# Releasing gathered k and v rows by exact counts, and other uses of the PSUM banks, in a graph attention kernel

**Trace summary.** The page is one execution under the profiler, slowest core; times in us unless marked ns, Lnnn a source line. Parts: engine busy times, 40 slices in busy tenths (PEclk is TensorE's granted clock), DMA queues, the critical chain, the costliest instruction groups (busy, mean ns, idle before and its releaser), DMA issues. The chain is left out here.

```text
span 3167.8 us, 46485 instructions
## 1 busy us (share of the span) xinstructions
PE 2532.1 (80%) x9912; PEld 1863.5 (59%) x9912; DVE 2165.3 (68%) x3472; ACT 1170.4 (37%) x4350; POOL 1646.0 (52%) x1559
## 2 busy tenths in 40 slices
PE   1888777774988879977878669788785999599998
PEld 1766444442865557754545358556564767477776
DVE  5775778788966766657878888676474454566665
ACT  0554566664000021136666600000353322155554
POOL 0111767777677731146776777777132443255555
PEclk8999888887999989988888779999897999899999
DMA  2666777876677776667777757777432332251110
GB/s 101 243 233 239 238 234 246 248 231 193 190 215 223 216 235 217 198 215 240 241 242 239 226 153 214 218 222 221 157 133 93 115 111 93 102 163 41 40 45 34
DMA packets 244223, 574.89 MB, mean 181 GB/s; under 512 B 32642, under 2 KB 70894, under 8 KB 242834
## 3 DMA queue, kind: packets, MB, share of 16 engines
q0 software_dynamic: 100160, 328.28, 35.2%
q1 hardware_dynamic: 126546, 212.27, 19.7%
q10 hardware_dynamic: 17280, 31.63, 2.7%
HBM read 465.00 MB, written 107.06 MB: 181 GB/s over the span
## 5 line engine op out<-in xcount | busy, mean ns | idle before, releaser
L1319 POOL DMA_INDIRECT edge_ring<-v_rows,edges_src x626 | 616.0, 984 | 238.9 <-issue 128.2
L1319 POOL DMA_INDIRECT edge_ring<-k_rows,edges_src x626 | 591.8, 945 | 276.3 <-issue 128.2
L1628 PE MATMUL edge_psA<-layer_q_space 128*128 128x256 f32 (+1 forms) x2656 | 634.2, 392 | 107.7 <-DVE layer_q_space L1452 100.0
L1628 PEld LDWEIGHTS edge_psA<-layer_q_space 128*128 128x128 f32 x2656 | 493.2, 191 | 248.5 <-issue 180.9
L1452 DVE TENSOR_TENSOR layer_q_space<-edge_ring,edge_psQ 128x512 f32<-128x512 f32 x664 | 429.5, 683 | 175.4 <-SPq L1260 145.7
L1375 DVE TENSOR_TENSOR edge_ring<-edge_psQ,edge_ring 128x512 f32<-128x512 f32 x532 | 346.9, 683 | 131.9 <-ACT edge_ring L1464 64.4
L1464 ACT ACTIVATE edge_ring<-edge_ring 128x64 f32<-128x64 f32 x1328 | 320.0, 242 | 312.7 <-DVE edge_ring L1375 312.7
L1581 PE MATMUL edge_psQ<-layer_q_space,edge_hotT 128*128 x1064 | 363.8, 476 | 62.2 <-ACT edge_hotT L1489 36.1
L108 PE MATMUL proj_psP<-proj_w,proj_xT 128*128 128x512 f32 x1440 | 355.5, 404 | 12.5 <-DVE proj_xT L859 4.0
L1581 PEld LDWEIGHTS edge_psQ<-layer_q_space,edge_hotT 128*128 128x128 f32 x1064 | 237.7, 231 | 156.5 <-issue 103.9
L108 PEld LDWEIGHTS proj_psP<-proj_w,proj_xT 128*128 128x128 f32 x1440 | 271.6, 192 | 79.7 <-issue 9.1
(11 more groups left out here) (303 smaller groups left out, 3605.2 us busy)
## 6 DMA issues: line engine op xcount, KB each, us to landing
v_xT<-proj_xT SPq DMA_DIRECT2D x40, 512.0 KB, 4.8
edge_x_halves<-v_xT SPq DMA_DIRECT2D x80, 256.0 KB, 4.8
agg_rows<-layer_q_space ACTq DMA_DIRECT2D x40, 260.0 KB, 3.9
base_rows<-proj_enc SPq DMA_DIRECT2D x40, 256.0 KB, 2.1
k_rows<-proj_out ACTq DMA_DIRECT2D x40, 256.0 KB, 3.9
v_rows<-edge_ring ACTq DMA_DIRECT2D x40, 256.0 KB, 4.0
edge_ring<-k_rows,edges_src POOLq DMA_INDIRECT x626, 3.8
edge_ring<-v_rows,edges_src POOLq DMA_INDIRECT x626, 3.7
```

The source lines that it names most:

```text
L1319: pool.indirect_dma_start(ring[:, buffer[n], :], None, rows, bass.IndirectOffsetOnAxis(ap=T["src"][:, t:t + 1], axis=0)).then_inc(landed[b ...
L1628: last = pe.matmul(psA[:, bass.ds(d % 2, 1), e, 0:hi - lo].rearrange("p o w -> p (o w)"), hot[:, s % R, :], wv[:, s % R, lo:hi], start=Fal ...
```

**Old kernel.**

| | us |
|---|---|
| median of 3 runs | 3170.1 (3169.5 to 3174.96) |
| profiled execution, time | 3169.63 |
| profiled execution, span | 3167.8 |
| TensorE busy | 2532.1 (80%) |
| VectorE busy | 2165.3 (68%) |
| GpSimd busy | 1646.0 (52%) |
| ScalarE busy | 1170.4 (37%) |

**Task.**

```python
for l in range(L):                      # L = 2, H = 8 heads of D = 64
    q = (x @ Wq[l] + bq[l]).reshape(N, H, D)
    k = (x @ Wk[l] + bk[l]).reshape(N, H, D)
    v = (x @ Wv[l] + bv[l]).reshape(N, H, D)
    a = (q[dst] * k[src]).sum(-1) * scale
    amax = jax.ops.segment_max(a, dst, num_segments=N)
    ...
    e = jnp.exp(a - amax[dst])
    denom = jax.ops.segment_sum(e, dst, num_segments=N)
    alpha = e / (denom[dst] + 1e-16)
    agg = jax.ops.segment_sum(alpha[:, :, None] * v[src], dst, num_segments=N).reshape(N, C)
    x = agg + (x @ Ws[l] + bs[l]) + enc
```

**Modification.** While the edges are indexed, a third matrix product gives for every edge tile the number of slots up to its last one (`slots_of`). SyncE loads these counts four at a time, waits until the tile's last slot has been used, and counts `k_released` or `v_released` up; GpSimd waits on those. The projection of v gets two banks that take turns, the spread rows one instead of two, and the matmul that spreads a row is issued after the wait for the batch's one-hot matrix. v's projection begins one batch later, and its weights are loaded after the third arrival. In both projection stages the three products rotate through four banks.

```diff
+                c.then(vec.tensor_scalar(opened[:], slot[0:NT, :], begins[:, 2:3], None, ALU.is_ge))
...
+                c.then(vec.tensor_tensor(past[:], slot[:], pst[0][:, 0:SLOTS], ALU.subtract))
...
+                c.then(vec.tensor_scalar(T["slots_of"], past[96:P, :], 1.0, float(USED), ALU.add, ALU.min))
...
+                pe.matmul(pst[0][:, 0:SLOTS], step_up[:], opened[:], start=True, stop=True).then_inc(stepped, 1)
...
-        psP = [m.ps(f"psP{i}", [P, C]) for i in range(3)]
+        psP = [m.ps(f"psP{i}", [P, C]) for i in range(4)]
...
-                        if i:
-
-                            pe.wait_ge(ready, i * 3 + j - 2)
-                        else:
+                        if i * 3 + j >= 4:
+
+                            pe.wait_ge(ready, i * 3 + j - 3)
+                        if i == 0:
...
+def last_slots(nc, engine, T, block, n):
+
+    return nc.values_load_multi_w_load_instructions(T["slots_of"][0:1, bass.ds(block, n)], engines=[engine.engine],
+                                                    min_val=1, max_val=USED)[1]
...
-        V_AT = [3 + i * 10 // 3 for i in range(NT)]
+        V_AT = [4 + i * 10 // 3 for i in range(NT)]
...
-        psV = psA[:, 0, 1, :]
-        psB = [psA[:, 1, i, :] for i in range(2)]
+        psV = [psA[:, i, 1, :] for i in range(2)]
+        psB = psA[:, 1, 0, :]
...
+                def release(r, used):
+
+                    if r < 0:
+                        return
+                    if r // B not in ends_of:
+                        ends_of.clear()
+                        ends_of[r // B] = last_slots(nc, sp, T, r // B * B, B)
+                    sp.wait_ge(used, ends_of[r // B][r % B])
+                    sp.sem_inc(k_released if used is multiplied else v_released, 1)
...
                         for t in range((k - 1) * PER_ROWS, min(k * PER_ROWS, ET) if k < BLOCKS - 1 else ET):
+                            release(t + AHEAD - NB, multiplied)
                             arrive(t, k_arrived)
...
                 for t in range(ET):
+                    if t + AHEAD < ET:
+                        release(t + AHEAD - NV, weighted)
                     arrive(ET + t, v_arrived)
...
-                        pool.wait_ge(multiplied, t - NB + NT + 1)
+                        pool.wait_ge(k_released, t - NB + 1)
...
-                        pool.wait_ge(multiplied, min(n - NB + NT + 1, USED))
+                        pool.wait_ge(k_released, n - NB + 1)
...
-                        pool.wait_ge(weighted, t - NV + NT + 1)
+                        pool.wait_ge(v_released, t - NV + 1)
...
-                    if j >= 2:
-
-                        pe.wait_ge(distant, j - 1)
-                    pe.matmul(psB[j % 2], ones[:], rows_at[k % 2][0:1, at * P:at * P + B * P], start=True, stop=True
+                    if j:
+
+                        pe.wait_ge(distant, j)
+                    pe.matmul(psB, ones[:], rows_at[k % 2][0:1, at * P:at * P + B * P], start=True, stop=True
...
-                        else:
-
-                            pe.wait_ge(v_kept, i)
-                        pe.matmul(psV, ones_r[:], spare_row(2 * KC, slice(0, 2)), start=True, stop=False)
+                        if i >= 2:
+
+                            pe.wait_ge(v_kept, i - 1)
+                        pe.matmul(psV[i % 2], ones_r[:], spare_row(2 * KC, slice(0, 2)), start=True, stop=False)
...
-                    if j + 1 < BATCHES:
-                        spread_row(j + 1)
                     tiles = node_tiles(nc, pe, T, j * B, B)
                     for i, k in v_steps.get(j, ()):
                         project_v(i, k)
                     pe.wait_ge(hotT_ready, j + 1)
+                    if j + 1 < BATCHES:
+                        spread_row(j + 1)
```

More of the change, by code:

```diff
@@ L185, in share_edges @@
     numbers = mem.sb("numbers", [P, SLOTS], I32)
-    T["tile_of"], T["k_arrival"], T["v_arrival"] = (numbers[r:r + 32, :] for r in (0, 32, 64))
+    T["tile_of"], T["k_arrival"], T["v_arrival"], T["slots_of"] = (numbers[r:r + 32, :] for r in (0, 32, 64, 96))
     T["local"] = mem.sb("local", [P, SLOTS + U // 2])
@@ L361, in index_edges @@
         etile = m.sb("etile", [P, SLOTS])
-        diag = m.sb("diag", [NT, 2, NT])
-        begins = m.sb("begins", [NT, 2])
+        diag = m.sb("diag", [NT, 3, NT])
+        begins = m.sb("begins", [NT, 3])
         begun = m.sb("begun", [NT, SLOTS])
+        opened = m.sb("opened", [NT, SLOTS])
+        past = m.sb("past", [P, SLOTS])
         step_up = m.sb("step_up", [NT, P])
@@ L490, in _ @@
                 c.then(vec.tensor_tensor(diag[:, 1, :], dshift[0:NT, :], ident, ALU.mult))
+                c.then(vec.tensor_tensor(diag[:, 2, :], flo[0:NT, :], ident, ALU.mult))
                 c.wait()
@@ L497, in _ @@
                 vec.nop().then_inc(begun_done, 1)
-                vec.wait_ge(stepped, 2)
+                vec.wait_ge(stepped, 3)
                 c.then(vec.tensor_scalar(tile_of[:], psd[:], -1.0, None, ALU.add))
@@ L762, in _ @@
                     for j in range(3):
-                        if i:
-                            pe.wait_ge(ready, i * 3 + j - 2)
-                        else:
+                        if i * 3 + j >= 4:
+                            pe.wait_ge(ready, i * 3 + j - 3)
+                        if i == 0:
                             pe.wait_ge(w_lows, (j + 1) * KC)
                         for k in range(KC):
-                            last = product(pe, psP[j][:], [xT[:, i % 2, h, k, :] for h in range(2)],
+                            last = product(pe, psP[(3 * i + j) % 4][:], [xT[:, i % 2, h, k, :] for h in range(2)],
                                            [w[:, h, j * KC + k, :] for h in range(2)],
@@ L914, in add @@
                         vec.wait_ge(biased, i + 1)
-                        vec.tensor_tensor(enc[:, b, :], psP[j][:], enc[:, b, :], ALU.add).then_inc(ready, 1)
+                        vec.tensor_tensor(enc[:, b, :], psP[(3 * i + j) % 4][:], enc[:, b, :], ALU.add).then_inc(ready, 1)
                         return
@@ L922, in add @@
                     into = qsum[:] if j == Q_ else out[:, b, :]
-                    vec.tensor_tensor(into, psP[j][:], bias[:, j, :], ALU.add).then_inc(ready, 1)
+                    vec.tensor_tensor(into, psP[(3 * i + j) % 4][:], bias[:, j, :], ALU.add).then_inc(ready, 1)
                 for i in range(NT):
@@ L1183, in edge_attention @@
         PER_ROWS = 8
+        AHEAD = 6
         ring = m.sb("ring", [P, NV, C])
@@ L1248, in edge_attention @@
         ones_high = m.sem("ones_high")
+        k_released, v_released = m.sem("k_released"), m.sem("v_released")
         k_arrived, v_arrived = m.sem("k_arrived"), m.sem("v_arrived")
@@ L1260, in arrive @@
                     sp.sem_inc(signal, 1)
+                ends_of = {}
+                def release(r, used):
[6 more added lines that the diff above has]
+                    sp.sem_inc(k_released if used is multiplied else v_released, 1)
                 def load_half(h):
@@ L1289, in _ @@
                                  ).then_inc(rows_in[k % 2], 16)
[L1290 to L1296, removed]
                     for h in halves_by_block.pop(k, ()):
@@ L1300, in _ @@
                         for t in range((k - 1) * PER_ROWS, min(k * PER_ROWS, ET) if k < BLOCKS - 1 else ET):
+                            release(t + AHEAD - NB, multiplied)
                             arrive(t, k_arrived)
+                            if t == 2:
+                                sp.dma_start(wv_parts.rearrange("p h k c -> p (h k c)"), later_v["w"]
+                                             ).then_inc(wv_in, 16)
+                                sp.dma_start(bias_rows, later_v["bias"].rearrange("o (h c) -> (o h) c", h=2)
+                                             ).then_inc(wv_in, 16)
+                                for h in range(XH):
+                                    load_half(h)
                 assert not halves_by_block
+                for r in range(ET + AHEAD - NB, ET - 3):
+                    release(r, multiplied)
                 sp.wait_ge(queried, USED)
                 sp.dma_start(masks, T["mask_rows"]).then_inc(masks_in, 16)
+                for r in range(ET - 3, ET - 1):
+                    release(r, multiplied)
+                sp.wait_ge(multiplied, USED)
+                sp.sem_inc(k_released, 1)
+                ends_of.clear()
                 sp.wait_ge(stored, len(parts))
@@ L1471, in keep_v @@
                         act.wait_ge(v_stored, i * 16)
-                    act.copy(v_new, psV).then_inc(v_kept, 1)
+                    act.copy(v_new, psV[i % 2]).then_inc(v_kept, 1)
                 def store_v(i):
@@ L1482, in _ @@
                     act.wait_ge(spread, j + 1)
-                    act.activation(apart[:, j % 2, :], psB[j % 2], ACT.Abs,
+                    act.activation(apart[:, j % 2, :], psB, ACT.Abs,
```

(2 more changed lines are left out.)

**Forecast.** The prediction took the stream of row gathers to bound both edge passes. It summed 3170 - 41 (releases) - 4 (v banks and fourth projection bank) + 3 (SyncE's loads) = 3128 us, with a range of 3098 to 3162 us.

**After the run.** Change in run time: -0.47%.

| | before | after |
|---|---|---|
| median, us | 3170.32 (5 runs, 3169.5 to 3178.96) | 3158.79 (5 runs, 3154.36 to 3161.87) |
| ratio to before | | 0.9953, 95% interval 0.9937 to 0.9970 |
| span of the profiled execution, us | 3167.8 | 3160.2 |

The kernel became 11.5 us faster by the medians, 0.47% by the ratio. The forecast was 42 us. The profiled pair shows a difference of 7.6 us, and this can be placed by stage. All times are differences of start times read from the traces: a pass runs from the start of VectorE's first product to the start of its last.

What follows compares the result with a forecast made beforehand.

Steps and rivals of the forecast that it cites:

- These 41 us lie on the path: Both edge passes: GpSimd's idle time before releases, 20.2 us in k and 20.5 us in v, all comes off the time.
- both edge passes: k and v passes, both bound by row gathers: 1.25 us a tile, 1252 gathers, about 1565 us of the span.
- one wait of 8.8 us: v pass: a GpSimd wait of 8.8 us, taken to be the first v gather past the 48 buffers.
- The banks of the edge stage: Edge stage: two v banks remove TensorE's 24.2 us eviction wait, but TensorE runs ahead of need in k; 2 us gained.
- TensorE's wait for the eviction of v: k pass: 24.2 us of TensorE waiting, taken away by two banks for v, with 2 us of it counted.
- The projection's fourth bank: Projections: takes at most the few us of wait before their products, mostly released by the transposed input; 2 us gained.
- SyncE's added loads: Edge passes: one added load for four tiles delays arrivals a little, costing 3 us.
- The way to slower that the prediction named: SyncE's single order: loads and late-release waits hold back arrivals or spread rows; adds 58 us, giving 3183 us; slower 0.09.
- 0.35 us a batch: Slower case, SyncE's order: cost per batch over 166 batches in two passes, adding 58 us.

**Why the prediction was wrong.**

The direction was right; the gain was forecast at 42 us and measured at 11.5 us. What gain there is comes from the exact releases, which alone give 0.9921 (0.9904 to 0.9937), 25 us, and in the trace 17.3 us of these lie in the v passes. The main cause that so little is left of it is the part with the banks for v and for the spread rows, which makes the kernel slower: alone it takes 1.0051 of the time before (1.0034 to 1.0069, some 16 us). With it, halves of the input of v's projection arrive too late, so that TensorE, and VectorE behind it, stood still seven times for 6.3 to 9.2 us in the two k passes; with these loads put half a block sooner the long waits are gone and the kernel is some 10 us faster. The second cause is that the k passes had little to gain from earlier gathers, at most 7.5 us and not 20.2 us.

- **"These 41 us lie on the path" is the step that failed for the releases.** The prediction called both edge passes bound by the gathers and took all the idle time of GpSimd before a release as removable: 20.2 us in the k passes and 20.5 us in the v passes. In the v passes that held: with the releases alone they are 8.6 and 8.7 us shorter, 17.3 us together. The prediction's guess that one wait of 8.8 us there is the first gather past the 48 buffers was right as well: it is the 49th, and its wait fell from 8.82 to 0.30 us. In the k passes it did not hold: with the releases alone they are 2.2 and 5.3 us shorter, and of that a kernel whose k passes were left as before showed 3.8 us too. A gather that waits for a buffer says only that the consumer is behind. The rows of VectorE said which of the two is the limit: in the k pass of layer 0 it waited 21.2 us for arrivals, 12.42 us of them before the first tile, and 74.3 us on ScalarE and TensorE; in the v pass of layer 0 it waited 74.3 us for arrivals and for nothing else of size. (That both sums are 74.3 us is chance.) The prediction read the v pass alone and spoke of "both edge passes".
- **The banks of the edge stage were forecast at -2 us and cost about 16 us.** That TensorE's wait for the eviction of v would vanish and bring almost nothing was right; TensorE now waits for ScalarE's one-hot matrix instead. TensorE's waits on ScalarE and on loads in the k pass of layer 0 add up to 83.2 us before (24.2 for the eviction, 26.5 for the spread rows' load, 19.0 and 0.6 for the one-hot matrix, 12.9 for the halves of v's input) and to 92.2 us with the edge banks alone (58.9 for the one-hot matrix, 25.2 for the halves, 8.1 for the rows' load). What the prediction didn't price is what happens to those halves. SyncE loads them at the start of a block of two batches, in its one order behind the arrivals, and v's projection was moved by one batch. With the loads put half a block sooner, the changed kernel took 3145.45 us, ratio 0.9920 (0.9903 to 0.9937), and the k passes fell from 433.4 and 435.9 us to 426.1 and 424.9 us. By the middles of the ratios that brings back 0.33%, or 10 us, of the 16 us; the intervals leave room for all of it. Why the halves come so late is in part open. The shift and the rounding are what the code offers, but the kernel before loads two halves in every five blocks as tightly and waits at most 3.0 us for one in layer 0, where the changed kernel waits up to 7.3 us. Neither the shift alone nor the kernel before with its loads sooner was run. The rest of the cost was not isolated either. A candidate is the load of v's projection weights after the third arrival: it runs in the midst of the first gathers, and VectorE waits 5.10 us for its second batch where it waited 1.96 us before, although its first product comes 1.3 us sooner after the first gather (10.7 us, not 12.0 us). Against it speaks that the wait is 4.66 us also with the halves loaded sooner, where the k pass is as short as with the releases alone. A kernel with that load alone moved was not run.
- **The projection's fourth bank was forecast at 2 us; alone it gives 0.27% by time (0.10 to 0.44), some 8 us.** The prediction was right that the largest releaser of TensorE's waits there is the transposed input: of 12.5 us of idle time it ends 7.6 us (4.0 in layer 0, 3.6 in layer 1), and waits for a bank are 4.5 us, which are gone with four banks. So the size was too small even by the waits, and the waits don't account for all of the gain: the stretch from the last v product of layer 0 to the first gather of layer 1 became 6.2 us shorter with 2.7 us of such waits in it. What the rest is was not isolated, and in layer 0 the first gather came no sooner (310.3 us, before 308.6 us). The Trainium skill, in Perfetto Trace Analysis, section Matmuls, says that independent groups of matmuls should rotate through different PSUM banks, so that the eviction of one overlaps the next. The projection agrees, with its 4.5 us of waits gone. The two banks for v show no such gain: the wait of 24.2 us for the eviction is gone there too, and the kernel with them and the other edits of the edge stage is slower. They were not run alone.
- **SyncE's added loads were forecast to cost 3 us.** No row shows such a cost by itself. The first k gather starts 5.2 us later than before, with the whole change and with the releases alone. But it starts only 2.2 us later with the edge banks alone, where the same counts are made while the edges are indexed, and 1.7 us later with the fourth projection bank alone, where they aren't. So at most a few us can be put down to the indexing, which has an added product and four more vector instructions; the first projection matmul comes 1.65 us later (89.71 us, not 88.06 us).
- **The way to slower that the prediction named, SyncE's single order of arrivals, releases and row loads, was half right.** SyncE's order did delay loads so that TensorE stood still for some 7 us at a time. But it was not one that the prediction named, and the release waits didn't do it: with the edge banks alone and no release by SyncE the same waits of up to 9.0 us appear, and with the releases alone they don't. What held the halves back are the arrivals that stand ahead of a block: SyncE's row load of a block, which the halves follow, came 3.4 to 5.2 us after the issue of the last gather of the block before, and the median landing of a gather takes 3.8 us. The prediction priced its way by 0.35 us a batch, which no row shows. The Trainium skill, in DMA: Bandwidth & Descriptors, section Anatomy of one DMA — SWDGE (gpsimd) path, says that DMA engines wait on no semaphore and that any such wait is held at the issuing sequencer before dispatch. The trace agrees for SyncE's loads as well: the buffer of the half was free from 612.6 us on, its load was issued at 631.92 us, right behind SyncE's row load of that block, and TensorE stood idle from 629.7 us on.

What bounds the k pass once no load is late was read, not isolated: with the halves loaded sooner VectorE is busy for 342 us of the 426 us in layer 0, and its largest waits are those on ScalarE's reduction, 56.1 us.

**What to carry to other kernels.**

A producer that waits for a free buffer is no proof that a deeper ring helps: look at the consumer in the same stretch, and count only what it waits for arrivals after the ring has filled. Judge a stage by its own rows and not by its neighbour's, even where the two share a ring and an engine. When a change shifts a step of a schedule by one, print the schedule of everything that is derived from it with a division, such as loads that go out by blocks; here one number in that division is worth 10 us in the changed kernel, which with it is as fast as its best part alone. And before a stage's difference of a few us is explained, look at the same stage in a kernel that leaves it alone: here it differed by up to 4.9 us.

**What the runs showed of the hardware.**

The two scans of the segment maximum on VectorE stretch the gathers that GpSimd issues meanwhile. GpSimd's and VectorE's timelines of layer 0 after the change:

```profile
770.86 5.93 POOL L1357 DMA_INDIRECT edge_ring<-v_rows,edges_src  x1 [0.30 <-issue]
777.10 5.49 POOL L1357 DMA_INDIRECT edge_ring<-v_rows,edges_src  x1 [0.30 <-issue]
```

```profile
770.29 5.76 DVE L1428 TENSOR_TENSOR_SCAN layer_q_space<-layer_q_space 128x2688 f32<-128x2688 bf16 x1
776.08 5.76 DVE L1430 TENSOR_TENSOR_SCAN layer_q_space<-layer_q_space 128x2688 f32<-128x2688 bf16 x1
```

A gather takes 0.95 us at the median and 5.93 and 5.49 us here, and each ends 0.7 to 0.8 us after the scan that it met. Together they take 9.5 us more in each layer, before the change (5.91 and 5.49 us) as after it. Before the change that cost the gathers from the 49th on nothing, since the 49th waited for a product of VectorE in any case. After it no such wait stands between the scans and the pass that the gathers set, so by this reading the 9.5 us, or a part of them, have come onto the path; no run tried it. The Trainium skill, in SBUF — State Buffer, section Who interferes with whom, says that a VectorE instruction with two SBUF inputs contends with a GpSimd instruction that reads SBUF, and calls the shared port pair an exclusive lock. The trace agrees with it: these scans have both inputs in SBUF, while beside VectorE's products of the k pass, of which one input is in PSUM, a gather takes 0.95 us. No run here tried the scans with one input elsewhere.
